# A fused graph kernel: the order of parts in the projection loop, and work moved from the softmax stage into the stages before it

### What is the reference?

```python
xn = layernorm(x, ln_g, ln_b)
q, k, v = xn @ Wq + bq, xn @ Wk + bk, xn @ Wv + bv          # read at src (q) and dst (k, v)
scores = einsum('ehd,ehd->eh', q[src], k[dst]) * SCALE
ws = scores * edge_attr_8
e = exp(ws - segment_max(ws, src)[src])
att = e / (segment_sum(e, src)[src] + 1e-16)
values = segment_sum(att[:, :, None] * v[dst], src)
values = (values @ W1 + b1) @ W2 + b2                       # the kernel forms W1 @ W2 once
x = layernorm(x + (x + values))
# then two graph convolutions with W0_1, W1_1, W0_2, W1_2, and a last layer norm
```

### What does the change do?

1. Setup: GpSimd sends the first 16 of the 79 parts of the node list at the end of the setup; the projection sends the other 63.
2. Projection, order: x is fetched five tiles ahead instead of four; VectorE makes the low parts ahead of the norm, ScalarE makes the high parts first; the last two tiles' q with k is multiplied on VectorE.
3. Projection, added: W0_1 and W1_1 are split in tiles 3 to 6 and 11 to 14; behind the last tile W1 is turned and split and the bias product is made; SyncE starts the load of `near` as soon as all rows are sent.
4. Softmax stage: the comparison of neighbouring keys is made with the edges along partitions (125x20), and its flags are turned together with the scores, in place of a comparison and a scaling on 9x2500. W1, W0_1 and W1_1 are gone from this stage; GpSimd splits W2 only and then fetches the first group of fillers.
5. Attention: the first group of fillers is there already, and the second is fetched behind the first two fetches of x.

```diff
 # setup, GpSimd
+                    pool.wait_ge(c_pos, 1)
+                    send_places(pool, 0, FIRST, pool.to_reg(N - 1))          # FIRST = 16
 # projection, GpSimd
-                    at(fetch, a.later(4))
+                    at(fetch, a.later(5))
-                    if 0 <= a.c < ET - 2:
-                        send_places(NC * a.c // (ET - 2), NC * (a.c + 1) // (ET - 2))
+                    if 0 <= a.c < ET - 1:
+                        send_places(pool, FIRST + LISTS * a.c // (ET - 1), FIRST + LISTS * (a.c + 1) // (ET - 1), bound["N"])
 # projection, ScalarE
                 def step(a):
+                    at(high, a.later(1))
                     at(deviation, a.later(3))
+                    for i, first in enumerate(FIRST_W):                      # FIRST_W = (3, 11)
+                        if first <= a.c < first + KC:
+                            high_weight(i, a.c - first)
                     at(rank_src, a.later(1))
-                    at(high, a.later(1))
                     at(rank_dst, a.later(1))
 ...
+                for m in range(KC):
+                    high_w1(m)
 # projection, VectorE
                     at(moments, a.later(3))
+                    at(low, a.later(1))
                     at(norm, a.later(2))
                     at(q_rows, a)
                     at(reciprocal, a.later(3))
+                    if a.c - 1 < OWN:                                        # OWN = ET - 2
+                        at(scores, a.later(-1))
+                        at(weigh, a.later(-1))
+                    for i, first in enumerate(FIRST_W):
+                        if first <= a.c - 1 < first + KC:
+                            low_weight(i, a.c - 1 - first)
+                    at(k_rows, a)
+                    if a.c >= OWN:
+                        at(multiply, a)
+                        at(scores, a)
+                        at(weigh, a)
                     at(place, a.later(1))
-                    at(low, a.later(1))
-                    at(scores, a.later(-1))
-                    at(weigh, a.later(-1))
-                    at(k_rows, a)
 ...
+                for m in range(KC):
+                    low_w1(m)
+                biases()
 # projection, SyncE
+                    for b4 in range(4):
+                        sp.wait_ge(sent_row[b4], 16 * (ET // 4))
+                    for rows in PARTS:
+                        sp.dma_start(near[rows, :, :], by_src[:, WS:ROW].rearrange("(t p) f -> p t f", p=T)[rows, :, :]).then_inc(s_in, 16)
 # softmax stage, VectorE
-                nc.vector.tensor_tensor(same[:, 1:E], key9[0:R, 1:E], key9[0:R, 0:E - 1], ALU.is_equal).then_inc(s_same, 1)
-                dve.wait_ge(s_same, 1)
-                nc.vector.tensor_scalar(gap[:, :], same[:, :], 1.0, -GAP, ALU.subtract, ALU.mult).then_inc(s_gap, 1)
-                places()
+                nc.vector.tensor_scalar(field[:, :, GAPS:WIDE], again[:, :].rearrange("p (t o) -> p t o", o=1).to_broadcast([T, ET, R]),
+                                        1.0, -GAP, ALU.subtract, ALU.mult).then_inc(s_f9, 1)
+                places()
+                dve.wait_ge(s_t, 1)
+                nc.vector.tensor_copy(gap[:, 1:E + 1].rearrange("r (b c) -> r b c", b=NB), wide_gaps).then_inc(s_gap, 1)
 # softmax stage, GpSimd
-                low(0)
-                low(1)
-                low(2)
+                pool.wait_ge(s_pick, 5)
+                fetch_fillers(pool, 0, pool.to_reg(N - 1))
 # softmax stage, TensorE, the order after the change
+                for t in range(ET):
+                    last = nc.tensor.transpose(wide_at(t, WIDE), field[:, t, :], ident[0:T, 0:T])
+                last.then_inc(s_t, 1)
+                pe.wait_ge(s_lo, 1)
+                product_w12(0)
+                product_w12(1)
+                pe.wait_ge(s_gap, 2)
+                pe.wait_ge(s_val, 1)
                 for t in range(ET):
                     last = nc.tensor.transpose(wide_at(t, T), near[:, t, SRC - WS:SRC - WS + 1].to_broadcast([T, T]), ident[0:T, 0:T])
                 last.then_inc(s_t, 1)
+                pe.wait_ge(s_keys, 1)
                 product_w12(2)
                 product_w12(3)
 # attention, GpSimd
+                    if a.c == -1:
+                        fetch_fillers(pool, 1, bound["N"])
-                fetch_fillers(pool, 0, bound["N"])
                 clear_lists()
-                fetch_fillers(pool, 1, bound["N"])
```

More of the change, by code:

```diff
@@ L209, in build @@
         raw = [raw_weights.enter_context(nc.sbuf_tensor(f"w_raw{i}", [P, KC, D], F32, side="right")) for i in range(3)]
+        hi, lo = ([[w1_parts.enter_context(nc.sbuf_tensor(f"p_{n}{j}_{b}", [P, KC, P], F32R, side="right")) for b in range(2)]
+                   for j in range(2)] for n in ("hi", "lo"))
+        w1t = [[hi[m % 2][m // 2], lo[m % 2][m // 2]] for m in range(KC)]
         q_w = [query_weights.enter_context(nc.sbuf_tensor(f"w_query_{p}", [P, KC, D], F32R, side="right")) for p in ("hi", "lo")]
@@ L216, in build, with send_places @@
         ones, before = sb("ones", [P, P]), sb("before", [P, P])
+        node_i, place_i = sb("node_i", [P, NC], I32), sb("place_i", [P, NC], I32)
+        c_list, s_in = nc.alloc_semaphore("c_list"), nc.alloc_semaphore("s_in")
+        near = sb("src_fields", [T, ET, FIELDS])
+        FIRST, LISTS = 16, NC - 16
+        def send_places(pool, first, end, bound):
+            for t in range(first, end):
+                alone(pool)
+                pool.indirect_dma_start(order, bass.IndirectOffsetOnAxis(ap=place_i[:, t:t + 1], axis=0), node_i[:, t:t + 1], None,
+                                        bounds_check=bound, oob_is_err=False).then_inc(c_list, 16)
         with ExitStack() as ph:
@@ L236, in build @@
             xh = [[sb(f"xh{j}_{b}", [T, D]) for b in range(2)] for j in range(2)]
-            hi = [[sb(f"p_hi{j}_{b}", [P, KC, P], F32R) for b in range(2)] for j in range(2)]
-            lo = [[sb(f"p_lo{j}_{b}", [P, KC, P], F32R) for b in range(2)] for j in range(2)]
             tp = [ps(f"p_tp{j}") for j in range(2)]
@@ L248, in build, with w1_bank @@
             CE = 5
-            node_i, place_i = sb("node_i", [P, NC], I32), sb("place_i", [P, NC], I32)
-            c_made, c_pos, c_list = sem("c_made"), sem("c_pos"), sem("c_list")
+            c_made, c_pos = sem("c_made"), sem("c_pos")
+            w_dh, w_dl, w_raw_in = sem("w_dh"), sem("w_dl"), sem("w_raw_in")
+            w_t1, w_h1, w_l1, w_cmm, w_cev = sem("w_t1"), sem("w_h1"), sem("w_l1"), sem("w_cmm"), sem("w_cev")
+            def w1_bank(m):
+                return (tp[0], tp[1], qkv[0][0], qkv[1][0])[m]
             project_sems = list(part_sems)
@@ L253, in build @@
             UN = 4
+            OWN = ET - 2
+            FIRST_W = (3, 11)
             def project_gpsimd(pool, ahead):
@@ L292, in project_gpsimd @@
                     return
[L294 to L298, removed]
                 def step_all(a):
                     step(a)
-                    if 0 <= a.c < ET - 2:
-                        send_places(NC * a.c // (ET - 2), NC * (a.c + 1) // (ET - 2))
-                pool.wait_ge(c_pos, 1)
+                    if 0 <= a.c < ET - 1:
+                        send_places(pool, FIRST + LISTS * a.c // (ET - 1), FIRST + LISTS * (a.c + 1) // (ET - 1), bound["N"])
+                fetch(Tile(None, 4, UN, ET))
                 tiles(pool, step_all, ET, UN, after=1)
-                for b4 in range(4):
-                    pool.wait_ge(sent_row[b4], 16 * (ET // 4))
                 pool.wait_ge(c_list, 16 * NC)
@@ L342, in norms, with high_weight, high_w1 @@
                     at(high, a.later(1))
+                def high_weight(i, k):
+                    if k == 0:
+                        act.wait_ge(w_raw_in, 16 * i + 16)
+                    nc.scalar.activation((dense1_w, conv1_w)[i][0][:, k, :], raw[1][:, k, :], ACT.Copy).then_inc(w_dh, 1)
+                def high_w1(m):
+                    act.wait_ge(w_t1, m + 1)
+                    act.wait_ge(p_mm[2], ET - 1 + m // 2)
+                    nc.scalar.activation(w1t[m][0][:, :, :], w1_bank(m).rearrange("p (k c) -> p k c", k=KC), ACT.Copy).then_inc(w_h1, 1)
                 def step(a):
+                    at(high, a.later(1))
                     at(deviation, a.later(3))
+                    for i, first in enumerate(FIRST_W):
+                        if first <= a.c < first + KC:
+                            high_weight(i, a.c - first)
                     at(rank_src, a.later(1))
-                    at(high, a.later(1))
                     at(rank_dst, a.later(1))
@@ L420, in v_rows, with multiply @@
                     nc.vector.tensor_scalar(row[b][0:T, RANKB:RANKB + 1], sums[:, 1, bass.ds(a.t, 1)], float(E - 1), 0.5, ALU.add, ALU.mult)
-                    nc.vector.tensor_copy(row[b][0:T, SRC:EW + 1], edge_f[:, :, bass.ds(a.t, 1)].rearrange("p j o -> p (j o)"))
```

(156 more changed lines are left out.)

30 lines of the change are left out of this document (14 added, 16 removed).

### What does the profiler show before the change?

One profiled execution on the slowest core, in us unless ns is written; L12 is line 12 of the kernel. 1 busy time (PEld: TensorE's weight loads), 2 busy tenths in 40 slices (PEclk: granted clock), 3 DMA queues, 4 the chain that ended last, 5 costly groups with the idle time before them and its releaser, 6 DMA issues. The chain is left out here.

```text
span 1193.8 us, 15605 instructions
## 1 busy us (share of the span) xinstructions
PE 1042.4 (87%) x4756; PEld 799.3 (67%) x4756; DVE 788.6 (66%) x1813; ACT 547.7 (46%) x916; POOL 765.4 (64%) x751
## 2 busy tenths in 40 slices
PE   4599888967589999895899999999999998999984
PEld 2387666756468878784677777777777666776762
DVE  7666666647766666743577877555567766688883
ACT  3365455613244444332354445444444345577752
POOL 5267888743677767763556657666566585488872
PEclk9799999988699999897899999999999999999997
DMA  8432222111253346312546533322244586667771
GB/s 261 133 104 79 79 64 67 62 36 39 44 89 98 89 116 193 97 54 78 175 133 193 168 133 91 100 82 82 87 127 153 190 269 221 201 186 220 244 261 68
DMA packets 91958, 154.28 MB, mean 129 GB/s; under 512 B 36562, under 2 KB 36812, under 8 KB 91626
## 3 DMA queue, kind: packets, MB, share of 16 engines
q0 software_dynamic: 36912, 77.95, 22.2%
q1 hardware_dynamic: 53600, 72.84, 18.6%
q10 hardware_dynamic: 1364, 2.50, 0.8%
HBM read 102.07 MB, written 67.95 MB: 142 GB/s over the span
## 5 line engine op out<-in xcount | busy, mean ns | idle before, releaser
L190 PE MATMUL n_mm<-w_slot_hi,n_hi 128*128 128x512 f32 (+2 forms) x276 | 115.1, 417 | 1.1 <-DVE n_lo L2246 1.1
L190 PE MATMUL n_mm<-w_slot_lo,n_hi 128*128 128x512 f32 (+2 forms) x276 | 109.1, 395 | 0.0
L190 PE MATMUL n_mm<-w_slot_hi,n_lo 128*128 128x512 f32 (+2 forms) x276 | 109.0, 395 | 0.0
L1609 POOL DMA_INDIRECT out<-n_s,node_of x39 | 40.5, 1040 | 95.7 <-ACT n_s L1680 67.7
L330 ACT ACTIVATE waste<-key_row,key_col 125x2500 bf16<-125x2500 f32 x40 | 94.7, 2368 | 5.7 <-PEq L160 5.7
L297 POOL DMA_INDIRECT order<-node_i,place_i x79 | 77.5, 982 | 24.1 <-issue 24.1
L190 PE MATMUL n_mm<-w_dense_hi,n_hi 128*128 128x512 f32 x196 | 87.7, 447 | 3.6 <-DVE n_h L1734 3.6
L190 PE MATMUL n_mm<-w_dense_lo,n_hi 128*128 128x512 f32 x196 | 78.6, 401 | 0.0
L190 PE MATMUL n_mm<-w_dense_hi,n_lo 128*128 128x512 f32 x196 | 78.4, 400 | 0.0
L1603 POOL TENSOR_TENSOR n_xs<-n_xs,half_c 128x512 f32<-128x512 f32 (+1 forms) x55 | 71.3, 1297 | 2.6 <-DMA n_xs<-in_x,node_of 1.4
L266 POOL DMA_INDIRECT xg<-in_x,edge_i x40 | 44.5, 1112 | 39.8 <-issue 38.0
(11 more groups left out here) (401 smaller groups left out, 3390.8 us busy)
## 6 DMA issues: line engine op xcount, KB each, us to landing
neigh<-res SPq DMA_DIRECT2D x60, 256.0 KB, 2.9
x_src<-x SPq DMA_DIRECT2D x20, 256.0 KB
z_rows<-z SPq DMA_DIRECT2D x20, 256.0 KB, 2.9
z_rows<-res SPq DMA_DIRECT2D x20, 256.0 KB, 2.3
n_xs<-x_src SPq DMA_DIRECT2D x20, 256.0 KB, 3.9
x_mid<-n_x SPq DMA_DIRECT2D x19, 256.0 KB, 2.3
m_mid<-n_h SPq DMA_DIRECT2D x19, 256.0 KB, 3.5
n_xs<-x_mid SPq DMA_DIRECT2D x19, 256.0 KB, 3.0
```

Source lines behind the costliest of these rows:

```text
L190: last = nc.tensor.matmul(bank[0:m, :], a[:, k, 0:m], b[:, k, :], start=(n == 0), stop=(n == 3 * KC - 1))
L1609: self.pool.indirect_dma_start(out, bass.IndirectOffsetOnAxis(ap=node_of[0:m, c:c + 1], axis=0), s2[c % NS][0:m, :], None, bounds_check=se ...
```

### What were the times without the change?

| | |
|---|---|
| median of three runs | 1191.68 us |
| profiled execution | 1195.54 us, span 1193.8 us, mean granted clock 0.948 |
| PE, DVE, ACT, POOL busy over the span | 87%, 66%, 46%, 64% |
| projection: first and last matmul of a product start | 49.9 us and about 255.5 us |
| last row of edges leaves GpSimd | 259.4 us |
| softmax stage | 267.1 us to about 309 us |
| granted clock from 258 to 330 us | 0.69 |

### Faster or slower?

The kernel now needs 3.1% less time.

The changed kernel takes 1156.09 us, median of four runs (1153.41 to 1157.61), beside 1192.80 us for the kernel before in four runs. The ratio is 0.9688, with a 95% interval from 0.9663 to 0.9713: 36.7 us less. The forecast was 1167 us with a range down to 1157. The direction was right; the gain is half as large again as forecast and lies just outside the range.

What follows compares the result with a forecast made beforehand. The prediction took GpSimd to be all but full in the projection and TensorE to bound its loop after the change; 1191.7 - 13 + 3 - 11 - 4 = 1167 us, range 1157 to 1178.

Steps and rivals of the forecast that it cites:

- bound by TensorE: Projection loop: with GpSimd relieved, TensorE sets the pace; 20 tiles in 191 to 194 us in place of 206.
- the one that gave GpSimd 9.7 us in each tile: Projection loop: GpSimd's need falls from about 11 us to about 9.7 us a tile once sixteen list parts leave.
- the forecast's own figure for TensorE, 9.4 us a tile: Projection loop: TensorE's own work is about 9.4 us a tile, yet a tile takes 10.4 before the change.
- A step that failed and was hidden: Setup: sixteen list parts, 20.6 us, fit into 30.2 us in which GpSimd stood idle, so they are free.
- the relief of GpSimd: Projection: sixteen list parts, 20.6 us, leave a GpSimd that is all but full, with 68 parts in 175 us.
- the earlier low parts: Projection: low parts, for which TensorE waits 16.2 us, come sooner after the change.
- VectorE's 25.4 us of waiting for fetched x: Projection loop before the change: VectorE waits 25.4 us for fetched x; after it the fetches come sooner.
- The end of the projection: Behind the last product: turning W1, the bias product and three VectorE operations end after the last row landed, about 3 us lost.
- The softmax stage: Stage of 42 us falls to about 31, a gain of 11; scan starts about 12 us in, TensorE then still has work.
- The attention: Start of the attention: first x fetch, behind eight filler fetches, comes about 12 us sooner; 4 us reach the end.
- The strongest way to be slower: Projection: VectorE becomes the bound, tiles take 11.5 us, the 22 us loss gives 1192 us; chances: same 0.04, slower 0.02.

### Why the forecast had the direction right and the size too small

**The main cause, the loop.** The 36.7 us come for the most part from the projection loop: its 20 tiles take 186.3 us where 206.0 stood before, and with the lists and the old order both put back the kernel takes 20.4 us more. The forecast said that GpSimd was all but full before, and that with 16 list parts gone the loop would be bound by TensorE, 13 us shorter. The bound is right: between 54 and 236 us TensorE was busy 165.8 of 182 us before and 182.0 of 182 after. The size was wrong. The step that failed is the one that gave GpSimd 9.7 us in each tile and so expected 191 to 194 us; the forecast's own figure for TensorE, 9.4 us a tile, would have given 188. GpSimd's load counts as a sum. In the 186.3 us of the changed loop it is busy 139.6 us with 35.4 us of issue gaps, 175 us or 8.8 us a tile, since 32 of the 40 fetches of x fall into the loop and the last of them starts at 194.9 us. In between GpSimd may lag: VectorE waited 22.8 us for its products, and none of that reached TensorE.

**A step that failed and was hidden: the list parts in the setup.** The forecast put the 16 parts at nothing, since GpSimd stood idle for 30.2 us in the setup. They take 24.1 us there and can start only at 23.2 us, so GpSimd ends at 47.3 us where VectorE is done at 44.6. With all list parts back in the loop the first product starts at 46.8 us, in the changed kernel at 50.4: 3.6 us lost. It does not show against the kernel before only because VectorE waited 3.96 us for a bias in that one profiled execution. Whether it does so in each was not looked at.

**What it needed.** The forecast named the relief of GpSimd and the earlier low parts side by side and did not ask what each brings alone. Moving 16 list parts into the setup with the old order brings 8.0 us (1176.5 to 1168.5). The new order with all lists in the loop brings 5.3 us (1176.5 to 1171.2). Both bring 20.4. With the lists in the loop, the new order makes VectorE stand 53.4 us at the scores for GpSimd, and TensorE waits 12.7 us for the one buffer into which it writes v. With the old order, VectorE waits 21.0 us for ScalarE's count ahead of the low part, and TensorE waits 10.6 us for low parts. Each remedy leaves or uncovers a wait that the other removes, and only with both does TensorE run through.

**What did not matter.** The forecast read VectorE's 25.4 us of waiting for fetched x as part of the loss. Fetching four tiles ahead instead of five, with all else changed, costs nothing (1156.06 us against 1156.09), though VectorE waits 14.5 us for x again. VectorE's waits for ScalarE and GpSimd shrink by more than that, from 46.3 to 26.3 us, so it waits for x in time in which it had to wait anyway. In the old order this was not tried.

**The end of the projection: wrong sign.** The forecast charged 3 us for the turn of W1, the bias product and three VectorE operations behind the last tile. The trace shows 3.3 us gained: 11.2 us from the last product to the next stage before, 7.9 after. This step, 6.3 us off, weighs about as much in the sum as the loop's. The forecast gave no working for its 3 us; two sizes read from the profile before give about that, and both are wrong. The first is the new work: from its durations in the old softmax stage it would end some 11 us behind the last product, and it ends 7.0 us behind it. The matmuls follow the products without a pause at a granted clock of 1.0, the level of 2.4 GHz, and the 16 transposes take 1.8 us; in the old softmax stage, behind 11 us of idle TensorE, they took 3.65. The two scalings take 0.43 and 0.42 us where they took 0.87 and 1.48. The second is the change of stage, some 3.5 us by that working, which is no fixed cost. With VectorE last to finish it takes 1.0 us. With GpSimd last, waiting for the landing of its own DMA, it takes 4.8 us from the landing: with that wait and the late load of the fields put back the gap was 9.5 us, and the kernel took 1161.3 us, 5.2 us more. The added work takes no time of its own: it ends at 243.6 us, and with GpSimd's wait put back the next stage started at 246.2.

**The softmax stage: right, a little short.** The forecast was 11 us; the stage went from 42.8 to 28.8 us. That TensorE and not the scans would end it was right: VectorE waits 3.76 us for TensorE at the end. The scans start 8.8 us in, not 12, since the fields are there when the stage starts and most of the small VectorE operations run before GpSimd's split of W2 begins. With the late load of the fields put back the stage was 6.4 us longer, so close to half of the 14 us is the early load. The rest (the comparison of keys, W1 and the splits of the other weights) was not tried alone.

**The attention: right size, wrong reason.** The forecast expected an earlier first fetch of x to save 4 us at the start. The profile has 5.5 us, and with the fillers put back the kernel takes 7.0 us more. (The fillers are entries of the node list that GpSimd fetches ahead of x.) But the first use of x stands at 293.5 us with the early fillers and at 293.6 us without. The saving appears 150 us later, where GpSimd's queue, shorter by four fetches, no longer holds back the last fetches of x.

**How the parts add up.** Put back one group at a time, the loop's two parts cost 20.4 us, the end of the projection with the load of the fields 5.2 and the fillers 7.0, together 32.6 of the 36.7 us. The remaining 4 us have no experiment of their own.

**The strongest way to be slower** was VectorE as the bound with its wait for the low part in mid-step. It did not come about: VectorE was busy 130.9 of 182 us, and TensorE had no idle time there.

### What carries over to other kernels?

Where two engines both stand near the pace of a loop, test relief and order as a square of four kernels: here each alone gave 5 to 8 us and both 20. Work moved into another engine's idle time is free only if it also ends before that stage's last engine does; here it cost 3.6 us. An engine that feeds a loop through buffers is costed by the sum of its work over the loop, not by its work per step, and its lag is paid at the end of its queue, not where the work was added. Before a gap at a change of stage is charged as a fixed cost, read from the trace which engine came last and what it waited for.

### What did the runs show of the hardware beyond what was expected?

A scan of VectorE holds up an indirect DMA that GpSimd issues beside it. GpSimd in the softmax stage of the changed kernel:

```profile
252.00 1.32 POOL L879 DMA_INDIRECT filler<-order,filler_i  x1 [0.20 <-issue]
253.62 6.32 POOL L879 DMA_INDIRECT filler<-order,filler_i  x1 [0.30 <-issue]
260.24 5.06 POOL L879 DMA_INDIRECT filler<-order,filler_i  x1 [0.30 <-issue]
265.61 1.26 POOL L879 DMA_INDIRECT filler<-order,filler_i  x1 [0.30 <-issue]
```

The second and the third begin inside the scans of 253.49 and 258.88 us and end 1.1 us after each of them has ended; the other two take 1.3 us. The scans take 5.35 us with the fetches beside them and without. The Trainium skill says in "SBUF — State Buffer", section "Who interferes with whom", that a VectorE instruction with two SBUF inputs contends with a GpSimd instruction that reads SBUF. The traces agree: 6.32 and 5.06 us in place of 1.3. They also show how short the contended part of an indirect DMA is: the second fetch got through between the two scans, which stand 0.04 us apart, and ran its last 1.1 us beside the second scan without either holding up the other. In the setup a list part that began at 42.01 us, inside VectorE's 2.75 us operation on 125x2500 with two inputs, took 2.78 us in place of 0.97. In the other direction, VectorE's copy of 125x20 took 1.26 us while GpSimd was subtracting weights and 0.14 us while it was not.

A change of stage costs more when GpSimd's own indirect DMA comes last. Where GpSimd waited for the landing, the next stage started 4.8 us after it (6.7 us after the issuing instruction had ended); in the setup, where it waits for no landing, 3.1 us after the instruction had ended. Behind VectorE it took 1.0 us. What happens in that time the traces do not show.
